# Edge stages of a graph attention kernel: groups of 128 edges in place of 256, another order inside a round, five PSUM banks

## What was changed

A group becomes 128 edges: 1563 groups, padded to 1620, in 81 rounds of 20. A round still has twenty gathers. Each group has one product and one add, so a round has 20 adds in place of 10, and two words of block numbers. Three small PSUM areas move into one bank, so that five banks hold sums. The order of the work on ScalarE, TensorE and VectorE inside a round is new. The walk handles 13 chunks of 128 groups in place of 7.

```diff
-GE = 2 * P
+GE = P
-WG = 10
-WS = 2 * WG
+WG = 20
+WS = WG
+WORD = 10
...
         def blocks_of(eng, w):
-            word = eng.value_load(words[0:1, bass.ds(w, 1)], min_val=0, max_val=64 * 2 ** (WG - 1) - 1)
-            b = eng.snap(word & 63)
-            for g in range(WG):
...
+            for half in range(WG // WORD):
+                word = eng.value_load(words[0:1, bass.ds(w * (WG // WORD) + half, 1)], min_val=0, max_val=64 * 2 ** (WORD - 1) - 1)
+                b = eng.snap(word & 63)
+                for g in range(WORD):
...
-    BANKS = 3
-    BANK_OF = (0, 1, 2, 0, 1, 2, 0, 1, 2, 1)
-    CHUNKS = WG // 2
+    BANKS = 5
+    CHUNKS = WG // 4
...
-        ps_x = ph.ps("ps_x", [P, 512])
-        ps_turn, ps_fade = ps_x[:, 0:P], ps_x[:, P:P + H]
-        ps_m = ph.ps("ps_m", [P, 512])
-        ps_back = ps_m[:, 0:P]
-        ps_ad = ph.ps("ps_ad", [P, 512])
+        ps_s = ph.ps("ps_s", [P, 512])
+        ps_turn, ps_back, ps_fade = ps_s[:, 0:P], ps_s[:, P:2 * P], ps_s[:, 2 * P:2 * P + H]
+        ps_ad = ps_s[:, 512 - WS * KEPT:512]
...
             def step(i, n):        # ScalarE
+                if exists(i, n, 1 + RING):
+                    make_index(*later(i, n, 1 + RING))
+                if exists(i, n, 1):
+                    exponentials(*later(i, n, 1))
                 if exists(i, n) and exists(i, n, RING):
-                    make_index(i + 1, n)
                     load_node(i + 1, n)
                 if exists(i, n, 1):
-                    exponentials(*later(i, n, 1))
                     fades(*later(i, n, 1))
...
                     # TensorE, sums
-                    wait_past(pe, added, WG * w + g + 1 - since_bank(g))
-                    for j in range(2):
-                        mm = pe.matmul(ps_o[BANK_OF[g]][:, 0:GW], OH[:, 2 * g + j, :], G[n][:, 2 * g + j, :],
-                                       start=(j == 0), stop=(j == 1))
-                    mm.then_inc(summed, 1)
+                    wait_past(pe, added, WG * w + g + 1 - BANKS)
+                    pe.matmul(ps_o[g % BANKS][:, 0:GW], OH[:, g, :], G[n][:, g, :], start=True, stop=True).then_inc(summed, 1)
```

More of the change, by code:

```diff
@@ L113, in prepare_walk @@
     pad_rows = TG + 1
+    ROWS = 4
     with Phase(nc, "walk") as ph:
@@ L130, in prepare_walk @@
         row_blk = ph.sb("row_blk", [P, GC * P])
[L131 to L144, removed]
+        wordF = ph.sb("wordF", [P, NG // WORD, WORD])
+        wordS = ph.sb("wordS", [P, NG // WORD])
+        pow2 = ph.sb("pow2", [P, WORD])
+        Dg = ph.sb("Dg", [P, GC, P], I32)
+        Ng = ph.sb("Ng", [P, GC, P], I32)
+        Sg = ph.sb("Sg", [P, GC, P], I32)
+        Df = ph.sb("Df", [P, GC, P])
+        Nf = ph.sb("Nf", [P, GC, P])
+        Sf = ph.sb("Sf", [P, GC, P])
+        rel = ph.sb("rel", [P, GC, P])
+        relb = ph.sb("relb", [P, GC, P], BF16)
+        last = ph.sb("last", [P, GC, P])
+        lanes = ph.sb("lanes", [P, GC, 3, P], BF16)
+        links = ph.sb("links", [P, 2, 2, GC], BF16)
         before = ph.sb("before", [1, 2], BF16)
-        ps_row = ph.ps("ps_row", [P, 2, 512])
+        ps_row = ph.ps("ps_row", [P, ROWS, 512])
         ps_col = ph.ps("ps_col", [P, 512])
-        ps_tr = ph.ps("ps_tr", [P, 4, 512])
+        ps_tr = ph.ps("ps_tr", [P, 2, 512])
         pads_set = ph.sem("pads_set")
@@ L174, in prepare_walk @@
         block = ph.block()
-        rowT = -(-NG // 2)
+        rowT = -(-NG // ROWS)
         assert rowT <= 512
@@ L187, in by_lane @@
         def by_lane(ap, c, n):
-            return ap[2 * c * P:2 * (c * P + n)].rearrange("(p j) -> p j", j=2)
+            return ap[c * P:c * P + n].rearrange("(p j) -> p j", j=1)
         @block.sync
@@ L214, in _ @@
             for c, n in chunks():
-                sp.dma_start(dr["rel"][c * P:c * P + n, :], relb[0:n, c, :, :].rearrange("p j e -> p (j e)")
+                sp.dma_start(dr["rel"][c * P:c * P + n, :], relb[0:n, c, :]
                              ).then_inc(walk_out, 16)
@@ L220, in _ @@
             for c, n in chunks():
-                sp.dma_start(by_lane(dr["cont"][1:], c, n), links[0:n, 0, 1, c, :]).then_inc(cont_out, 16)
+                sp.dma_start(by_lane(dr["cont"][1:], c, n), links[0:n, 0, 1, c:c + 1]).then_inc(cont_out, 16)
             sp.wait_ge(cont_out, 16 * (GC + 1))
             for c, n in chunks():
-                sp.dma_start(links[0:n, 1, 1, c, :], by_lane(dr["cont"], c, n)).then_inc(cont_in, 16)
+                sp.dma_start(links[0:n, 1, 1, c:c + 1], by_lane(dr["cont"], c, n)).then_inc(cont_in, 16)
             sp.wait_ge(lanes_ready, 3)
             for c, n in chunks():
-                sp.dma_start(dr["lanes"].rearrange("(g j) x -> g (j x)", j=2)[c * P:c * P + n, :],
-                             lanes[0:n, c, :, :, :].rearrange("p j m e -> p (j m e)")).then_inc(walk_out, 16)
+                sp.dma_start(dr["lanes"][c * P:c * P + n, :],
+                             lanes[0:n, c, :, :].rearrange("p m e -> p (m e)")).then_inc(walk_out, 16)
             sp.wait_ge(links_ready, 2)
@@ L267, in _ @@
             for c in range(GC):
-                g.indirect_dma_start(Dg[:, c, :, :].rearrange("p a b -> p (a b)"), None, dr["dst_pad"],
+                g.indirect_dma_start(Dg[:, c, :], None, dr["dst_pad"],
                                      bass.IndirectOffsetOnAxis(grpI[:, c:c + 1], 0)).then_inc(dst_rows, 16)
-                g.indirect_dma_start(Ng[:, c, :, :].rearrange("p a b -> p (a b)"), None, dr["dst_next"],
+                g.indirect_dma_start(Ng[:, c, :], None, dr["dst_next"],
                                      bass.IndirectOffsetOnAxis(grpI[:, c:c + 1], 0)).then_inc(next_rows, 16)
-                g.indirect_dma_start(Sg[:, c, :, :].rearrange("p a b -> p (a b)"), None, dr["src_pad"],
+                g.indirect_dma_start(Sg[:, c, :], None, dr["src_pad"],
                                      bass.IndirectOffsetOnAxis(grpI[:, c:c + 1], 0)).then_inc(src_rows, 16)
@@ L278, in _ @@
             v.memset(ones[:, :], 1.0).then_inc(iotas, 1)
-            for n in range(1, WG):
+            for n in range(1, WORD):
                 ch.add(v.memset(pow2[:, n:n + 1], float(64 * 2 ** (n - 1))))
@@ L297, in _ @@
             ch.link(v.tensor_scalar(blk[:, :], blk[:, :], float(NB - 1), float(P), ALU.min, ALU.mult))
-            for c in range(2):
+            for c in range(ROWS):
                 ch.add(v.tensor_tensor(row_blk[:, c * rowT:(c + 1) * rowT], iota_g[:, c * rowT:(c + 1) * rowT],
@@ L303, in _ @@
             ch.link(v.tensor_scalar(row_blk[:, 0:NG], row_blk[:, 0:NG], float(NB - 1), None, ALU.min))
-            rb = row_blk[:, 0:NG].rearrange("p (w g) -> p w g", g=WG)
+            rb = row_blk[:, 0:NG].rearrange("p (w g) -> p w g", g=WORD)
             ch.add(v.tensor_copy(wordF[:, :, 0:1], rb[:, :, 0:1]))
-            ch.link(v.tensor_tensor(wordF[:, :, 1:WG], rb[:, :, 1:WG], rb[:, :, 0:WG - 1], ALU.subtract))
-            ch.link(v.tensor_tensor(wordF[:, :, 1:WG], wordF[:, :, 1:WG],
-                                    pow2[:, 1:WG].unsqueeze(1).broadcast_to([P, NW, WG - 1]), ALU.mult))
+            ch.link(v.tensor_tensor(wordF[:, :, 1:WORD], rb[:, :, 1:WORD], rb[:, :, 0:WORD - 1], ALU.subtract))
+            ch.link(v.tensor_tensor(wordF[:, :, 1:WORD], wordF[:, :, 1:WORD],
+                                    pow2[:, 1:WORD].unsqueeze(1).broadcast_to([P, NG // WORD, WORD - 1]), ALU.mult))
             ch.link(v.tensor_reduce(wordS[:, :], wordF[:, :, :], AX.X, ALU.add))
@@ L315, in _ @@
             v.wait_ge(src_rows, 16 * GC)
-            ch.add(v.tensor_copy(Df[:, :, :, :], Dg[:, :, :, :]))
-            ch.add(v.tensor_copy(Nf[:, :, :, :], Ng[:, :, :, :]))
-            v.tensor_copy(Sf[:, :, :, :], Sg[:, :, :, :]).then_inc(rows_ready, 1)
+            ch.add(v.tensor_copy(Df[:, :, :], Dg[:, :, :]))
+            ch.add(v.tensor_copy(Nf[:, :, :], Ng[:, :, :]))
+            v.tensor_copy(Sf[:, :, :], Sg[:, :, :]).then_inc(rows_ready, 1)
             ch.wait()
             for c in range(GC):
-                v.tensor_scalar(rel[:, c, :, :], Df[:, c, :, :], blk[:, c:c + 1], None, ALU.subtract).then_inc(rows_ready, 1)
-            v.tensor_tensor(last[:, :, :, :], Df[:, :, :, :], Nf[:, :, :, :], ALU.not_equal).then_inc(rows_ready, 1)
+                v.tensor_scalar(rel[:, c, :], Df[:, c, :], blk[:, c:c + 1], None, ALU.subtract).then_inc(rows_ready, 1)
+            v.tensor_tensor(last[:, :, :], Df[:, :, :], Nf[:, :, :], ALU.not_equal).then_inc(rows_ready, 1)
             for c in range(GC):
-                v.tensor_scalar(relb[:, c, :, :], Df[:, c, :, :], blk[:, c:c + 1], None, ALU.subtract).then_inc(rel_ready, 1)
-            lane = lanes[:, :, :, :, :].rearrange("p c j m e -> p (c j) m e")
-            nodes = Df[:, :, :, :].rearrange("p c j e -> p (c j) e")
+                v.tensor_scalar(relb[:, c, :], Df[:, c, :], blk[:, c:c + 1], None, ALU.subtract).then_inc(rel_ready, 1)
+            lane = lanes[:, :, :, :]
+            nodes = Df[:, :, :]
```

(181 more changed lines are left out.)

6 lines of the change are left out of this document (3 added, 3 removed).

## The computation

```python
xh = (h @ W).reshape(n, heads, d)
a_s = (xh * att_src).sum(-1)
a_d = (xh * att_dst).sum(-1)
alpha = leaky_relu(a_s[src] + a_d[dst], 0.2)
amax = segment_max(alpha, dst)
e = exp(alpha - amax[dst])
z = segment_sum(e, dst)
out = segment_sum(xh[src] * (e / z[dst])[:, :, None], dst)
```

## Baseline

| | |
|---|---|
| time, median of 3 runs | 8823.67 us (8822.92 to 8826.2) |
| profiled execution | 8823.45 us |
| its span | 8821.8 us |
| granted TensorE clock, mean | 0.743 of full speed |
| TensorE matmul busy | 4657.9 us (53%) |
| VectorE busy | 5588.8 us (63%) |
| GpSimd busy | 5323.3 us (60%) |
| ScalarE busy | 1157.6 us (13%) |

### Its profile

One profiled execution on the slowest core, in us unless ns is written; L12 is line 12 of the kernel. 1 busy time (PEld: TensorE's weight loads), 2 busy tenths in 40 slices (PEclk: granted clock), 3 DMA queues, 4 the chain that ended last, 5 costly groups with the idle time before them and its releaser, 6 DMA issues. The chain is left out here.

```text
span 8821.8 us, 125765 instructions
## 1 busy us (share of the span) xinstructions
PE 4657.9 (53%) x21027; PEld 3345.7 (38%) x21028; DVE 5588.8 (63%) x14940; ACT 1157.6 (13%) x4944; POOL 5323.3 (60%) x5881
## 2 busy tenths in 40 slices
PE   1853555555555645555555555355555555402992
PEld 1542344344344423444344443234443444202561
DVE  3564666666666756666666678566666666781333
ACT  0322111111111111111111102111111111000220
POOL 1104777777777367777777762777777777405114
PEclk6976777777777657777777775677777777755996
DMA  3004444444444244444444433444444444443114
GB/s 108 25 3 153 136 136 135 133 136 135 136 132 136 86 121 133 136 136 136 132 135 135 136 111 121 134 133 135 136 136 132 136 136 135 117 126 110 56 56 129
DMA packets 477313, 1065.02 MB, mean 121 GB/s; under 512 B 133014, under 2 KB 259620, under 8 KB 475180
## 3 DMA queue, kind: packets, MB, share of 16 engines
q0 software_dynamic: 271728, 750.68, 30.8%
q1 hardware_dynamic: 205164, 310.67, 10.2%
HBM read 960.74 MB, written 102.53 MB: 121 GB/s over the span
## 5 line engine op out<-in xcount | busy, mean ns | idle before, releaser
L969 POOL DMA_INDIRECT edges_G<-rows,edges_index x4980 | 4747.8, 953 | 1547.4 <-issue 1453.6
L1071 PE MATMUL edges_ps_o<-edges_G,edges_OH 128*128 128x264 f32 x9960 | 3323.1, 482 | 2758.6 <-DVE acc L1251 2707.1
L1071 PEld LDWEIGHTS edges_ps_o<-edges_G,edges_OH 128*128 128x128 f32 x9960 | 2197.2, 236 | 3598.8 <-DVE acc L1251 2983.9
L1233 DVE TENSOR_TENSOR edges_G<-edges_G,edges_ps_w 128x1024 f32<-128x1024 f32 x1245 | 1504.3, 1208 | 0.0
L1132 DVE TENSOR_TENSOR edges_tu<-edges_ad,edges_G 128x80 f32<-128x80 f32 x249 | 74.9, 301 | 1694.6 <-DMA edges_G<-rows,edges_index 1694.6
L1251 DVE TENSOR_TENSOR acc<-acc,edges_ps_o 128x264 f32 x2490 | 1037.0, 416 | 38.2 <-DVE acc L1251 4.5
L1225 DVE TENSOR_TENSOR edges_OH<-edges_ps_iota,relT 128x512 f32<-128x512 f32 x1245 | 844.9, 679 | 0.0
L996 ACT ACTIVATE edges_ps_w<-edges_diff 128x80 f32<-128x80 f32 x249 | 60.1, 242 | 5395.0 <-DVE edges_G L1233 5013.7
L988 ACT ACTIVATE edges_node<-terms 128x12 bf16 x2490 | 528.7, 212 | 248.2 <-issue 173.7
L2191 POOL DMA_DIRECT2D yslot<-experts_Y x105 | 56.8, 541 | 454.9 <-DVE experts_Y L2309 454.9
L2295 DVE TENSOR_TENSOR experts_hid<-experts_psH,b 128x512 f32<-128x512 f32 x105 | 72.7, 692 | 316.3 <-PE experts_psH L2215 316.3
(11 more groups left out here) (306 smaller groups left out, 5469.4 us busy)
## 6 DMA issues: line engine op xcount, KB each, us to landing
edges_rels<-rel SPq DMA_DIRECT2D x249, 640.0 KB
edges_G<-rows,edges_index POOLq DMA_INDIRECT x4980
edges_links<-links SPq DMA_DIRECT2D x1992, 0.1 KB
rows<-node_ext POOLq DMA_DIRECT2D x147, 130.0 KB, 2.5
node_rows<-rows SPq DMA_DIRECT2D x147, 130.0 KB, 2.1
h<-node_Hn POOLq DMA_DIRECT2D x147, 128.0 KB, 2.4
edges_masks<-lanes SPq DMA_DIRECT2D x996, 15.0 KB
experts_X<-xslot SPq DMA_DIRECT2D x105, 128.0 KB, 2.0
```

The lines of the kernel that those rows point to most:

```text
L969: g.indirect_dma_start(G[n][:, s, 0:RW], None, dr["rows"], bass.IndirectOffsetOnAxis(index[n][:, s:s + 1], 0)).then_inc(gathered[n], 16)
L1071: mm = pe.matmul(ps_o[BANK_OF[g]][:, 0:GW], OH[:, 2 * g + j, :], G[n][:, 2 * g + j, :], start=(j == 0), stop=(j == 1))
L1233: v.tensor_tensor(g4[:, :, :, 0:D], g4[:, :, :, 0:D], ps_w[:, 4 * k:4 * k + 4, :].unsqueeze(3).broadcast_to([P, 4, H, D]), ALU.mult).then_ ...
```

## Expected

The prediction took GpSimd's gathers to bound the edge stages, with VectorE just fitting under them: 8824 - 152 + 55 + 45 = 8772 us. With a little kept for rounds without margin, it said 8780 us, range 8715 to 8900.

## Measured

Run time went up by 8.9%.

| | before | after |
|---|---|---|
| time, median | 8823.69 us | 9610.72 us (9608.01 to 9614.25, 8 runs) |
| ratio | | 1.0893 (1.0881 to 1.0904) |
| span of the profiled execution | 8821.8 us | 9611.3 us |
| granted TensorE clock, mean | 0.743 | 0.683 |
| VectorE busy | 5588.8 us (63%) | 6683.9 us (70%) |

A forecast was written before the change was run, and what follows sets the result against it.

The forecast's parts named there:

- the price of a chained add: VectorE in edge rounds: an add waiting for its forerunner follows it after 0.54 us, twelve of twenty adds being such.
- a margin of 0.4 us: Edge rounds: VectorE's extra work of 6.4 us fits into its 6.8 us of waiting, so gathers keep the lead.
- The second word of block numbers: VectorE in each edge round: reading a second word may cost the 0.58 us seen before the fade.
- Gathers as the bound: Edge stages: GpSimd's gathers set the pace at 1.264 us each, 25.3 us for the twenty of a round.
- The gain from 120 fewer gathers (152 us): Three edge stages: 81 rounds instead of 83 save 120 gathers at 1.264 us, 152 us off the path.
- The walk (55 us): Walk, 13 chunks for 7: gathers about 22 us more, link transfers 14 us, other work 20 us, 55 us in all.
- The rounds after the last gather (45 us): Ends of three edge stages: three rounds each run at VectorE's pace, some 5 us longer each, 45 us.
- The way to the other side: Edge rounds: waits on TensorE's sums between chained adds make VectorE's round 26 us, kernel near 8940 us; slower given 0.26.

## Afterwards

### Why the prediction was wrong

The prediction said 8780 us (8715 to 8900), and the kernel took 9610.72 us.

**Main cause.** In the new order twelve of a round's twenty adds on VectorE stand right behind the add they wait for. Such an add starts 0.80 us after its forerunner, where a free one holds the engine for 0.34 us: the wait for the forerunner stands in front of three register operations that work out the address of the add's node block, so they run after the forerunner has ended (0.37 us idle) instead of under it. VectorE's round thereby became longer than the twenty gathers', and the edge stages' rounds went from 25.1 to 28.0 us. With the adds spread out between other work, TensorE's small products moved to fit, and nothing of the change undone, the kernel took 8812.55 us; with the address arithmetic removed and the order of every engine kept, 8785.84 us; with sixteen chained adds in place of twelve, 10022.68 us.

**The step that failed: the price of a chained add.** The prediction let the gathers set the pace as long as VectorE's extra work fits into the 6.8 us a round that it spent waiting for them. In that extra work a chained add was put at 0.54 us, read from the one add that follows the fade (the rescaling of the accumulator at the start of a round). That add goes to the same block as the fade in front of it, so its address was already there: no register operation of its line stands between the two. The twelve chained adds step to a new number and pay for the new address: 0.80 us. The sum came to 6.4 us more for VectorE against 6.8 us of waiting, a margin of 0.4 us. At the true price it is 12 x 0.26 = 3.1 us more. With the forecast's gather round of 25.3 us that gives 25.3 - 6.8 + 6.4 + 3.1 = 28.0 us a round, which is what the first stage's gathers show. The run without the arithmetic shows that the rest of the sum was near: there a chained add took 0.53 us, the round 25.1 us, and the kernel 8785.84 us. VectorE waited 4.7 / 20 = 0.2 us a round for gathers in it (4500 to 5000 us), so the margin was as thin as forecast. Part of its closeness to the 8780 forecast is luck: the walk cost 22 us more than forecast there (the first work behind it began at 236.1 us in place of 159.5), and the gathers gained 16 us more (168 us in three stages). The second word of block numbers, put at 0.58 us a round, showed as 6.7 / 20 = 0.3 us of idle time in front of an add, so the sum meets the 28.0 us only to some 0.3 us.

The right price stood in the trace of before. At the end of a stage VectorE has nothing left to put between the adds, and they follow each other (timeline of VectorE, end of the second edge stage of the kernel before):

```profile
5298.18 0.42 DVE L1251 TENSOR_TENSOR acc<-acc,edges_ps_o 128x264 f32 x1
5298.98 0.43 DVE L1251 TENSOR_TENSOR acc<-acc,edges_ps_o 128x264 f32 x1 [0.37 <-DVE acc L1251]
5299.77 0.43 DVE L1251 TENSOR_TENSOR acc<-acc,edges_ps_o 128x264 f32 x1 [0.37 <-DVE acc L1251]
5300.57 0.43 DVE L1251 TENSOR_TENSOR acc<-acc,edges_ps_o 128x264 f32 x1 [0.37 <-DVE acc L1251]
```

There the same adds already started 0.80 us apart, with the same 0.37 us idle.

**Gathers as the bound.** Right for the kernel before, and right again, though barely, once the adds are spread: 398 gathers in 500 us, 25.1 us a round, with VectorE waiting 0.3 us a round for them. In the changed kernel VectorE waited for gathers 138.1 us in all, in place of 1694.6.

**The gain from 120 fewer gathers (152 us).** It did not come in the changed kernel, as gathers no longer set the round. With the adds spread out the gathers of the first stage took 2032 us (907.4 to 2939.9) in place of 2086, so 53 us a stage, about 160 us in three: the term was right.

**The walk (55 us).** 79 us. The gathers took 24 us more, against 22 forecast, and the link transfers 34.22 - 16.30 = 18 us, against 14. The other work, put at 20 us, took some 37: the first gather started 12 us later (39.52 us in place of 27.59), and from the small stores between gathers and link transfers to the loads that follow them 23.5 us passed in place of 10.4. Why that stretch grew so much stays open.

**The rounds after the last gather (45 us).** 94 us a stage in place of 44, so 150 us in three. More rounds were left when the gathers ended, 81 adds of 20 a round in place of 29 of 10 a round in the first stage, so 4.1 rounds in place of 2.9, and each was longer (94 / 4.1 = 23 us in place of 44 / 2.9 = 15). With the adds spread out it was 66 us a stage, 22 us more than before where the forecast had 15.

**The way to the other side.** The forecast named waits for TensorE's sums between chained adds, 26 us a round and 8940 us. The place was right, the mechanism and the size were not: in the changed kernel from 4500 to 5000 us, 65.2 of the 91.0 us of idle time before adds ended with the add in front and 12.2 us with TensorE's sum.

**What is left of the change.** Without the chains it gains 0.2% (8812.55 us): some 160 us less of gathers, against 76 us more in the walk (the normalisation behind it began at 235.7 us in place of 159.5) and some 66 us more after the last gathers, (66 - 44) x 3.

### What to carry to other kernels

Before lengthening a chain of dependent instructions, price the link from a pair that does all that a link of the new chain does, a new register address included, not from the first pair that looks alike; the ends of stages, where nothing is left to fill in, are a good place to find one. An instruction that waits for the one in front of it and has an address held in registers is best kept apart from it by other work of the engine, which hides both the wait and the arithmetic. When work moves onto an engine whose spare time is nearly as large as the work, the sign of the result hangs on tenths of a microsecond a link.

### What the runs showed of the hardware

A wait placed in front of an instruction with a register address also held that address's arithmetic: two operations of 45 ns and one of 74 ns, and with the time between them 0.80 - 0.53 = 0.27 us an add.

A dependent add at a known address started 0.53 us after its forerunner, an independent instruction 0.34 us after an add of 0.42 us. The Trainium skill, page "VectorE: DVE Perf Modes", section "The DRAIN you can't avoid", says that the next operation does not start until the pipe empties, that one which is not held starts earlier, and that in a chain of eight copies a semaphore after each cost nothing extra. Here the independent instruction did start before the add's record had ended, as the page has it for one that is not held; but an add with a wait started 0.53 - 0.34 = 0.19 us later than an independent instruction, so for these adds a wait is not free, and the measurement decides.

GpSimd's gathers kept 1.26 us from start to start whether VectorE was busy 68% or 87% of the time (341 of 500 us before, 434 of 500 us with the adds spread out; 397 and 398 gathers in the same 500 us).
